# A four-block transformer chain on one core: the opening rebuilt, the stack rows interleaved, half as many stack transfers

**Profiler page.** The page is one execution under the profiler, slowest core; times in us unless marked ns, Lnnn a source line. Parts: engine busy times, 40 slices in busy tenths (PEclk is TensorE's granted clock), DMA queues, the critical chain, the costliest instruction groups (busy, mean ns, idle before and its releaser), DMA issues. The chain is left out here.

```text
span 1025.9 us, 28210 instructions
## 1 busy us (share of the span) xinstructions
PE 942.3 (92%) x8672; PEld 781.6 (76%) x8672; DVE 704.7 (69%) x1543; ACT 648.3 (63%) x1425; POOL 548.3 (53%) x688
## 2 busy tenths in 40 slices
PE   4348989999999999999999999999999999999864
PEld 3336777888888888888888888888888888887653
DVE  4335567777777777777777777777777777777442
ACT  1214667677667776767776767777677777766631
POOL 3513455566565565556656665565555666563441
PEclk9758999999999999999999999999999999999986
DMA  6642343454544544444445554444444445543230
GB/s 181 200 180 84 112 135 98 138 155 142 158 147 144 150 149 137 128 140 141 150 145 158 156 151 146 149 149 143 133 132 137 150 143 157 161 136 96 85 111 31
DMA packets 128651, 142.04 MB, mean 138 GB/s; under 512 B 18439, under 2 KB 119383, under 8 KB 128599
## 3 DMA queue, kind: packets, MB, share of 16 engines
q1 hardware_dynamic: 128598, 141.40, 44.9%
HBM read 76.80 MB, written 13.67 MB: 88 GB/s over the span
## 5 line engine op out<-in xcount | busy, mean ns | idle before, releaser
L1044 DVE TENSOR_REDUCE mx<-SN 128x2 f32<-128x512 f32 x512 | 329.2, 685 | 99.2 <-PE SN L502 95.3
L822 ACT ACTIVATE pt<-ST 128x512 f32<-128x512 f32 x512 | 276.6, 594 | 83.0 <-PE ST L498 81.0
L498 PE MATMUL ST<-qst,kst 50*128 50x256 f32 x1024 | 190.3, 308 | 10.9 <-ACT pt L822 2.8
L502 PE MATMUL SN<-kst,qst 49*128 49x256 f32 x1024 | 189.5, 310 | 8.4 <-DVE mx L1044 8.0
L498 PEld LDWEIGHTS ST<-qst,kst 50*128 50x128 f32 x1024 | 138.0, 188 | 60.5 <-issue 29.7
L502 PEld LDWEIGHTS SN<-kst,qst 49*128 49x128 f32 x1024 | 136.7, 190 | 10.0 <-DVE mx L1044 8.8
L479 PE MATMUL PV<-pt,vaug 128*32 128x256 f32 x2048 | 124.9, 385 | 0.0
L693 POOL TENSOR_TENSOR ss<-xsin,ss 128x512 fp32r<-128x512 f32 x32 | 41.5, 1296 | 133.3 <-ACT ss L804 130.6
L479 PEld LDWEIGHTS PV<-pt,vaug 128*32 128x32 f32 x2048 | 60.3, 110 | 45.3 <-ACT pt L822 6.2
L693 POOL TENSOR_TENSOR x2T<-x2f,x2T 128x512 fp32r<-128x512 f32 x32 | 41.1, 1285 | 88.7 <-ACT x2T L804 88.7
L415 PE MATMUL M<-lwp,x2T 128*128 128x320 f32 x384 | 69.0, 315 | 1.0 <-DVE ob L1174 1.0
(11 more groups left out here) (132 smaller groups left out, 2044.0 us busy)
## 6 DMA issues: line engine op xcount, KB each, us to landing
qst<-qp SPq DMA_DIRECT2D x384, 64.0 KB
kst<-kp SPq DMA_DIRECT2D x384, 64.0 KB
lwp<-lws SPq DMA_DIRECT2D x32, 640.0 KB, 6.8
xsin<-in_xsT SPq DMA_DIRECT2D x32, 512.0 KB, 3.5
adw<-in_wad SPq DMA_DIRECT2D x32, 322.5 KB, 4.1
pm<-in_pmask SPq DMA_DIRECT2D x32, 257.0 KB, 3.0
xr<-in_x SPq DMA_DIRECT2D x32, 256.0 KB, 4.2
out<-ob SPq DMA_DIRECT2D x32, 256.0 KB, 2.1
```

The lines of the kernel that those rows point to most:

```text
L498: keys = nc.tensor.matmul(ST[e][:, half * S:half * S + S], kst[par][lo_:lo_ + 50, pair, half * P:half * P + P], qst[par][lo_:lo_ + 50, pai ...
L502: rows_ = nc.tensor.matmul(SN[e][:, half * S:half * S + S], qst[odd][hi_:hi_ + 49, pair, half * P:half * P + P], kst[odd][hi_:hi_ + 49, pa ...
L822: nc.scalar.activation(pt[:, g, :, j, :], ST[s % 2][:].rearrange("p (h q) -> p h q", h=2), ACT.Exp, scale=SCALE).then_inc(sem("exp_done"), 1)
L1044: nc.vector.tensor_reduce(out=mx[odd][:, :, 8 * (s // 8) + PH * (1 - s % 2) + s // 2 % PH], in_=SN[s % 2][:].rearrange("p (h k) -> p h k", ...
```

**Starting point.**

- median of three runs: 1026.55 us
- profiled execution: 1027.74 us, its span 1025.9 us
- mean granted TensorE clock: 0.956 of full speed
- busy share PE / DVE / ACT / POOL: 92% / 69% / 63% / 53%
- step 0 starts at: 90.4 us of the span
- a step in the loop: 27.8 us

**Reference program.**

```
x = x + attention(x, fside, lens, Wq, Wk, Wv, Wo)   # 16 heads of 16: scores over x's keys, plus one own key
x = x + adapter(x, W1[lang], W2[lang])              # relu MLP to 64 and back, layer norm
x = x + x @ weight[subj].T + bias[subj]             # one 256x256 linear per subject
p = softmax(mask(kind, tanh(x @ W1 + b1) @ v)); x = x + (p @ x) / count
```

**Modification.**

1. The constants are packed on the host in two arrays (`fixed`, `early`); each load has its own semaphore, and SP and ACT both issue loads. The first item's inputs go first. Steps -2 and -1 have written-out lists of their own, and nothing stands ahead of them but the biases of q and k.
2. The folding of the tables is moved into steps 0 and 1, four tables in each. Its loads and stores are issued by ACT, its matmuls use PSUM banks that these steps leave free, the identity is added by POOL on the diagonal blocks only.
3. The stack rows are interleaved: part r of a row group goes to partitions r, r+4, r+8 and so on, ONES is 3, MROW 63, unused rows are zero. A copy then fills both heads at once: six copies of 128 KB in place of twelve of 64 KB, and the score matmuls contract 64 and 63 rows.

```diff
-SK = 16 * (2 * (3 + 3) + 1)
-ONES = 0
-ROW = 1
-MROW = 49
+SK = 16 * (3 + 3 + 1)
+ONES = 3
+MROW = 63
+EVERY = 4
+FOLD = ("h", "ad", "pT", "pool")
...
+            for r in range(3):                                    # stack_k; stack_q alike
+                eng.dma_start(kst[par][r:P:EVERY, pairs, :].bitcast(F32),
+                              kp[r // 2][:, half, :].bitcast(F32)).then_inc(sem(f"stack{half}"), 16)
...
                 def scores(pair):
-                                       kst[par][lo_:lo_ + 50, pair, half * P:half * P + P],
+                                       kst[par][lo_:lo_ + MROW + 1, pair, half * P:half * P + P],
...
+                def fold_next(name):                               # PE, steps 0 and 1
+                    j = 4 * t + FOLD.index(name)
+                    free(name)
+                    pe.wait_ge(ld_ln[j % 2], 16 * (j // 2 + 1))
+                    for hc in range(NC2):
+                        for oc in range(NC2):
+                            last = nc.tensor.matmul(bank[name][:, hc * A1:hc * A1 + A1], ...)
+                    last.then_inc(fold, 1)
...
+            def fold_load(j):                                      # ACT
+                if j >= 2:
+                    act.wait_ge(fold, j - 1)
+                    act.wait_ge(lsplit, j - 1)
+                    act.wait_ge(lhi, j - 1)
+                act.dma_start(lwn[j % 2], tokens(lw[j])).then_inc(ld_ln[j % 2], 16)
+                act.dma_start(lcat[j % 2][:, :, 0:D], tokens(lwT[j])).then_inc(ld_lc[j % 2], 16)
...
                 unit(8)
                 unit(9)
+                if folding(t):
+                    fold_store(4 * t)
+                    fold_load(4 * t + 2)
+                    fold_high(4 * t + 1)
...
+                if isinstance(t, int) and t == -1:                 # PE
+                    own_keys()
+                    queries()
+                    free("v")
+                    pe.wait_ge(sem("w_v"), 2)
+                    values("v", xs[odd], W["v"])
+                    keys_()
+                    output_bias()
+                    pe.wait_ge(sem("ones"), 64)
+                    scores(0)
+                    own_scores()
+                    scores(1)
+                    free("vs")
+                    values("vs", ss[odd], W["v"])
...
                 if on["F"]:                                        # SP
+                    if isinstance(t, int) and t == 2:
+                        sp.wait_ge(lsaved[0], 16 * SUBJ // 2)
+                        sp.wait_ge(lsaved[1], 16 * SUBJ // 2)
```

More of the change, by code:

```diff
@@ L258, in steps @@
         def steps(eng, step):
-            step(-1, 1)
-            eng.wait_ge(tables, 1)
-            for t in range(0, FIRST):
+            for t in range(-2, FIRST):
                 step(t, t % 2)
@@ L282, in _ @@
[L282 to L300, removed]
+            sp.dma_start(xsin[0][:, 1], xsT3[0][:, 1]).then_inc(sem("ld_xs0"), 16)
@@ L313, in stack_q @@
                 sp.wait_ge(sem("st_ready"), done(b - 2, UNITS, UNITS // 2 * (1 + half)))
[L314 to L318, removed]
+                for r in range(3):
+                    sp.dma_start(qst[par][r:P:EVERY, pairs, :].bitcast(F32),
+                                 qp[r % 2][:, half, :].bitcast(F32)).then_inc(sem(f"stack{half}"), 16)
                 sp.dma_start(kst[par][ONES:P:64, pairs, :].bitcast(F32),
@@ new lines, in own_scores @@
+                def own_scores():
+                    free("ss")
+                    pe.wait_ge(sem("pr0"), done(t + 1))
+                    pe.wait_ge(sem("prod"), done(t + 1))
+                    for i in range(2):
+                        for e in range(2):
+                            last = nc.tensor.matmul(bank["ss"][:, i * H:i * H + H], pr[:, e, i * P:i * P + P],
+                                                    heads[:, e, :], start=e == 0, stop=e == 1)
+                    last.then_inc(sem("ss_pe"), 1)
@@ new lines, in _, with output_bias @@
+            dve.wait_ge(sem("biases"), 3)
+            def output_bias():
+                split("o")
+                for c in range(NC2):
+                    nc.vector.tensor_copy(bvb[:, c, :], bcol[:, 8 + c:9 + c].to_broadcast([P, P])).then_inc(sem("bvb"), 1)
+                dve.wait_ge(sem("bop_pe"), 1)
+                after(nc.vector.tensor_tensor(bop[:], ST[1][:, 0:D], bos, ALU.add))
+                nc.vector.tensor_tensor(btab[:, D:NX], ST[1][0:SUBJ, D:NX], b3s, ALU.add).then_inc(btabd, 1)
@@ new lines, in step @@
+                if isinstance(t, int) and t == -1:
+                    products()
+                    output_bias()
+                    unit(0)
+                    unit(1)
+                    own_negated()
+                    for u in range(2, 8):
+                        unit(u)
+                    maxima(0, t + 1, odd).then_inc(sem("mneg0"), 1)
+                    for u in range(8, UNITS):
+                        unit(u)
+                    maxima(1, t + 1, odd).then_inc(sem("mneg1"), 1)
+                    return
@@ L1236 @@
-        "heads": c(heads.reshape(2, P, H).transpose(1, 0, 2)),
+        "lb": c(ins["L2_cond_bias"]), "fixed": c(fixed), "early": c(early),
         "kidx": np.tile(np.arange(S, dtype=np.float32), (B, 1)), "pmask": pmask,
```

587 lines of the change are left out of this document (338 added, 249 removed).

**Predicted.** The prediction took PE's own list to bound the loop and the ring of eight table folds the opening. Opening -48, folds +27 and loop 0 gave -21 us, forecast 1006 us, range 992 to 1023.

**After the run.** Faster: a run takes 2.6% less time than it did.

The changed kernel takes 1001.17 us (median of 4 runs, 999.17 to 1001.78). The kernel before took 1028.09 beside it (4 runs, 1025.27 to 1030.94). The ratio is 0.9735 [0.9701, 0.9768]: 27 us faster, where 21 had been forecast. The profiled execution of the changed kernel is one of 1001.78 us with a span of 1000.0.

What follows compares the result with a forecast made beforehand.

Steps and rivals of the forecast that it cites:

- Part 1: Opening before step 0: rebuilt loads and PE's list start step 0 at about 42 us instead of 90.4, gaining 48.
- The bound of 47: Opening: latest start of step 0, in us, with all projections at 2.9, slow copies and 2.2 us a pair.
- The second queue: Opening loads: SP and ACT issuing together add no bandwidth beyond 383 GB/s; if they did, first batch about 1.3 us sooner.
- Part 2: Folds moved into steps 0 and 1: matmuls, four load waits, ACT's lateness and lower clock cost 27 us, bounds 16 to 40.
- folds hide: Rival, steps 0 and 1: loads land before PE arrives, growth only 10 to 12 us, total 990; chance 0.17.
- ring keeps its pace: Rival, steps 0 and 1: tables 2 to 7 each cost 6.0 us, eating the whole gain or slower, 1039; chance 0.12.
- Part 3: Loop: fewer stack copies free SP, which nothing waited for, and 64-row score matmuls cost no more: 0 us.
- the bound of 1.7: Loop: the most, in us, that fewer copies can return, PE's two waits between 250 and 900 us together.
- The rows: Loop score matmuls: 64 contracted rows instead of 50 priced at 0; rival of proportional cost 43 us, 1049, chance 0.04.
- The sum: Whole kernel: -48 + 27 = -21 us, profiled execution 1027.74 to 1006.7, forecast rounded to 1006.

Runs made afterwards that it cites:

- E8: Changed kernel with the k copies of the second half issued ahead of the prompt mask's load on SP: 1000.41 us, 0.9730.
- E4: Changed kernel with four buffers instead of two for the fold matrices, so later tables load two tables earlier: 982.2 us, 0.9548.
- E1: Kernel before with the third part alone: interleaved stack rows, six copies of 128 KB in place of twelve of 64 KB: 1013.0 us, 0.9851.
- E3: Changed kernel with interleaved rows kept, but each stack copy cut into two of 64 KB again: 1004.05 us, 0.9768.
- E2: Kernel before with the second-half k copies moved ahead of the prompt mask's load on SP: 1046.6 us, 1.0179.
- E6: E3's kernel with twelve small loads that nobody reads on SP at the head of each of steps 2 to 5: 1026.25 us, 0.9978.
- E12: E1's kernel, but the k copies of the second half stay six of 64 KB, all others three of 128 KB: 1013.54 us, 0.9847.

**Why the prediction was right, and where it was not.**

- **Part 1**, -48 forecast, -45.7 measured. Link by link the chain came out: bias 5.2 forecast and 5.72 measured, first q 10.5 and 10.83, own k to 16.9 and 17.8, step 0 at 42 and 44.7 (the links as written add up to 41.3). Most of what was too long is the clock: k of item 0 and q of item 1 took 2.76 each and not 1.72, and pairs 2.2 and not 1.88. PE also waited 1.8 us for POOL ahead of that q, and the output bias took 1.0 and not 2.07. The size varies with the execution: with the upper level held longer, E8 starts step 0 at 41.7. The bound of 47 held it.
- **The second queue** brought no bandwidth: with SP and ACT both issuing, the changed kernel moves 350 to 398 GB/s from 3 to 9 us, the flat rate of the earlier trace rows.

```profile
GB/s 0 0 0 49 93 260 380 373 387 371 350 353 385 383 367 387 391 398 182 18 0 0 0 8 27 31 33 31 2 0 0 0 0 0 0 0 141 160 223 287
```

- **Part 2**, +27 forecast, +26.9 measured, for the reasons given: waits of 2.6 and 4.55 us at the tables named, against 2.5 and a shift of 5.1 that held the fold's own 0.98, and landings of 4.7 and 3.8 behind the load's issue, against 4.5 behind the store's. The sum came out closer than its terms, and that is luck: the eight folds were put at 7.9 us and take 10.6, some at the lower level; the four waits take 13.9; 2.4 are left where ACT's lateness and the clock had been put at 6.4. The rival *folds hide* fell with the waits, and E4 is what it would have needed: loads two tables earlier. The rival *ring keeps its pace* fell too, and E1 shows that the 6.0 us it rested on weren't the folds' alone.
- **Part 3**, 0 forecast and at most 1.7; about 7.5 us of gain lie past step 2. This is the step that failed: "The six copies fewer per half free SP, which nothing waited for". E1 shows 14.7 us in its place. I had read SP as slack since PE hardly waited for it. SP's own waits would have said otherwise: 2.1 us of pause in 27.8. And the bound of 1.7 counted the waits at their length, where each of 0.9 cost 2.4 with the clock behind it. By E3, whose steps 2 to 30 save 3.9 us, about half of that gain needs no halved copies. E3 has both the rebuilt opening and the interleaved rows, so which of them shortens steps 6 and 7 there is not settled.
- **The rows** cost nothing, 308 ns at 50 and at 64, as bounded.
- **The sum** missed by some 5 us and not by part 3's 7.5, since part 1 erred by 2.3 the other way: luck again.

The Trainium skill, DMA: Bandwidth & Descriptors, "Issuing engines are not separate DMA queues", calls the time to initiate a DMA usually small relative to the DMA itself. The loads agree: SP's row for `lbr` lasts 0.34 us, and it lands after 7.1. The stack copies don't: 0.63 us of SP each, with some 1.9 us from the last one's end to PE's read. And the sum is not small: in a loop step of the kernel before, SP's rows for 24 stack copies, two mask copies, two copies of maxima and seven loads and stores add up to some 20 of 27.8 us. 2.1 are its pause, and in the rest the profile names no wait.

**What to carry to other kernels.**

Read the pauses of a queue that only issues DMAs as you read an engine's: one with 2 us of pause in a step of 28 can be the next bound, and the order of its list is a trade between margins, as E2 shows. Price a wait on PE with what follows at the lower clock, not at its length. When work is moved from a serial opening into a pipeline, buy enough buffers that its loads run a whole round ahead: here that was worth 19 us more, beside the 27 of the change. And take more than one profile before a difference of 3 us in an opening is given a cause.

**What was not expected of the hardware.**

- A stack copy from SBUF to SBUF takes SP 0.63 us at 64 KB and at 128 KB; only their number counts for SP. As far as waits of PE show it, the interleaved ones land sooner: PE reads 1.47 us after the burst in E6 and E12, 1.92 in step 7 of the kernel before.
- ACT pays for issuing too: in steps 0 and 1, 0.38 to 0.61 us for a load of 256 KB and 1.0 to 1.35 for the one behind it. The prediction had bounded it by 0.63.
- PE need not wait long for the clock to fall: a wait of 0.9 us before the scores of step 6 was followed by 0.60, and waits of 1.4 us a pair in step -1 by 0.50, while 5 to 8 matmuls that nobody reads, in those waits, held 1.00. When it falls varies: from 28 to 32 and from 32 to 36 us the granted clock is 0.75 and 0.50 in the changed kernel, and 1.00 and 0.72 in E8, with the same step -1.
